# Two batches of edges share one range of 140 nodes in the first graph stage

**Profiler page.** The page is one execution under the profiler, slowest core; times in us unless marked ns, Lnnn a source line. Parts: engine busy times, 40 slices in busy tenths (PEclk is TensorE's granted clock), DMA queues, the critical chain, the costliest instruction groups (busy, mean ns, idle before and its releaser), DMA issues. The chain is left out here.

```text
span 4572.0 us, 69051 instructions
## 1 busy us (share of the span) xinstructions
PE 3934.4 (86%) x21342; PEld 3521.5 (77%) x21342; DVE 1733.2 (38%) x6524; ACT 1026.8 (22%) x2248; POOL 3080.1 (67%) x3233
## 2 busy tenths in 40 slices
PE   2899999999999999997999878888888777787888
PEld 1899999999999999997888766666666666666667
DVE  7334544444434444443666512222222222222222
ACT  3001101011101101111566212222222222222223
POOL 4676777777777777774222477777777777777771
PEclk7555765565656656566999889899989999999999
DMA  6333434343433434343111574444444444444441
GB/s 192 98 107 107 120 117 118 115 120 115 121 115 118 118 115 120 116 121 114 61 49 49 167 211 128 122 129 122 129 122 128 124 128 124 127 125 126 124 128 43
DMA packets 261451, 540.92 MB, mean 118 GB/s; under 512 B 59923, under 2 KB 135119, under 8 KB 261376
## 3 DMA queue, kind: packets, MB, share of 16 engines
q0 software_dynamic: 150672, 417.16, 32.3%
q10 hardware_dynamic: 70936, 75.36, 5.0%
q1 hardware_dynamic: 39768, 47.46, 3.3%
HBM read 480.63 MB, written 59.11 MB: 118 GB/s over the span
## 5 line engine op out<-in xcount | busy, mean ns | idle before, releaser
L785 POOL DMA_INDIRECT ring<-xn,index x1588 | 1506.2, 949 | 515.2 <-issue 471.9
L1959 POOL DMA_INDIRECT ring<-table,index x1516 | 1441.5, 951 | 482.9 <-issue 456.1
L942 PE MATMUL bank<-spare,ring 128*128 128x80 f32 (+2 forms) x6448 | 1520.0, 379 | 156.6 <-DVE spare L1041 82.6
L942 PEld LDWEIGHTS bank<-spare,ring 128*128 128x128 f32 x6448 | 1367.4, 291 | 171.8 <-issue 116.7
L2281 PE MATMUL bank<-ring,acc 128*32 128x264 f32 x3032 | 290.2, 521 | 335.5 <-DMA ring<-table,index 333.9
L2060 ACT ACTIVATE ework<-bank,bn 128x256 f32<-128x256 f32 x800 | 407.8, 560 | 561.4 <-PE bank L2303 379.5
L925 PE MATMUL bank<-cells,wblk 128*128 128x80 f32 x1632 | 503.6, 413 | 1.1 <-DVE acc L1060 1.1
L2281 PEld LDWEIGHTS bank<-ring,acc 128*32 128x32 f32 x3032 | 138.2, 140 | 451.8 <-issue 432.5
L925 PEld LDWEIGHTS bank<-cells,wblk 128*128 128x128 f32 x1632 | 433.4, 325 | 1.2 <-DVE cells L1068 1.2
L925 PE MATMUL bank<-spare,wblk 128*128 128x80 f32 x1600 | 418.0, 357 | 0.0
L1041 DVE TENSOR_SCALAR spare<-cell,scal 128x64 f32<-128x64 f32 (+1 forms) x1612 | 413.4, 338 | 0.1
(11 more groups left out here) (337 smaller groups left out, 3536.0 us busy)
## 6 DMA issues: line engine op xcount, KB each, us to landing
ring<-xn,index POOLq DMA_INDIRECT x1612, 2.8
ring<-table,index POOLq DMA_INDIRECT x1516, 2.8
sums<-acc ACTq DMA_DIRECT2D x101, 132.0 KB, 2.2
counts<-panel ACTq DMA_DIRECT2D x72, 140.0 KB
table<-frow SPq DMA_DIRECT2D x24, 264.0 KB, 3.0
nx<-in_x ACTq DMA_DIRECT2D x24, 256.0 KB
x<-nx ACTq DMA_DIRECT2D x24, 256.0 KB, 3.2
fx<-x SPq DMA_DIRECT2D x24, 256.0 KB
```

Source lines behind the costliest of these rows:

```text
L785: pool.indirect_dma_start(ring[:, m * BT + t, :], None, k.xn_d, bass.IndirectOffsetOnAxis(ap=index[m][:, t:t + 1], axis=0)).then_inc(got[m ...
L942: ins = pe.matmul(part_of(t, win[q][:, h, :]), ring[:, m * BT + q * QUAD + t, h * P:(h + 1) * P], part_of(t, onehot[:, (q * QUAD + t) % HE ...
L1959: pool.indirect_dma_start(ring[:, par * BT + t, :], None, k.table1_d, bass.IndirectOffsetOnAxis(ap=index[par][:, t:t + 1], axis=0)).then_i ...
```

**Old kernel.**

- time, median of 3 runs: 4568.88 us (4561.98 to 4573.68)
- time of the profiled execution: 4573.78 us
- span of its trace: 4572.0 us
- TensorE matmuls busy: 3934.4 us (86%)
- TensorE weight loads busy: 3521.5 us (77%)
- GpSimd busy: 3080.1 us (67%)
- VectorE busy: 1733.2 us (38%)
- ScalarE busy: 1026.8 us (22%)
- mean granted TensorE clock: 0.777

**Task.**

```python
msg = h[edge_src] * edge_norm[:, None]
seg = edge_rel * N + edge_dst
agg = jax.ops.segment_sum(msg, seg, num_segments=R * N)      # R = 8 relations
agg = agg.reshape(R, N, NUM_BASES, SUBMAT_IN)                # 8 blocks of 32
out = jnp.einsum('rnbi,rbio->nbo', agg, weight)
x = x + out
```

**Patch.** Two batches now share one buffer of cells, 140 nodes wide, so there are two buffers in place of four; batch 0 stands alone, then batches 1 and 2, 3 and 4 and so on. The base of every quad is counted from the first quad of its pair. The relation weights are applied, the result added and the cells cleared once for a pair, in every second batch. ScalarE stages the indices of a later batch once the sums of the batch before the current one are done; it does not wait for a weighing for that. The tables of bases and the test that the edges fit the narrow ranges are changed to match, and both buffers lie in memory that served other uses.

```diff
-WINDOW = 80
+WINDOW = 140
+PAIRED = 2 * QUADS
...
+assert H * CELLS <= 512 and H * WINDOW <= 512
...
-            first_of = base_row.rearrange("p (b q u) -> p b q u", q=QUADS, u=QUAD)[:, :, :, 0]
+            first_of = base_row[0:1, 0:BATCHES * BT:QUAD]
+            of_pairs, apart_of = (v[:, QUADS:].rearrange("p (g q) -> p g q", q=PAIRED) for v in (first_of, apart_b))
...
-            st.done(dve.tensor_scalar(k.base16[:], bases[0:1, :, 0], 0.0, float(COLS - P), ALU.max, ALU.min))
+            st.done(dve.tensor_scalar(k.base16[:, 0:1], base_row[0:1, 0:1], 0.0, float(COLS - WINDOW - AHEAD0),
+                                      ALU.max, ALU.min))
...
+            st.done(dve.tensor_scalar(k.base16[:, 1:], of_pairs[:, :, 0], 0.0, float(COLS - WINDOW - AHEAD0),
+                                      ALU.max, ALU.min))
...
+            st.done(dve.tensor_tensor(apart_of, of_pairs, of_pairs[:, :, 0:1].broadcast_to([1, BATCHES // 2, PAIRED]),
                                       ALU.subtract))
...
-        flat = [a.sb(f"cells{m}", [P, size])[:] for m in range(2)] + [k.spare[:, m * size:(m + 1) * size]
-                                                                     for m in range(2)]
+        flat = [k.spare[:, m * size:(m + 1) * size] for m in range(2)]
         cells = [v.rearrange("p (c n) -> p c n", n=WINDOW) for v in flat]
...
-        g_iota, g_hot = (flat[m][:, 0:RELS * P] for m in range(2))
+        g_hots = a.sb("g_hots0", [P, 2, RELS * P])
+        g_iota, g_hot = g_hots[:, 0, :], g_hots[:, 1, :]
...
+        def sums_of(m):
+
+            return (0, 1, 1, 0)[m]
+
+        def ends_pair(m):
+
+            return m % 2 == 1
+
+        def pair_before(m, n):
+
+            return 2 * n + (m - 1) // 2
...
-                act.wait_ge(windowed, STEP0 * j + LAG)
+                act.wait_ge(windowed, STEP0 // 2 * j + LAG // 2 + 1)
...
-                if window:
-                    act.wait_ge(done, b)
                 if gathers and later:
+                    if window:
+                        act.wait_ge(summed, QUADS * b)
                     stage_index(b + 3, (m + 3) % 4)
-                if window:
-                    act.copy(cells[(m - 1) % 4], zero[:].unsqueeze(2).broadcast_to([P, H * RELS, WINDOW])
+                if window and ends_pair(m):
+                    act.wait_ge(done, pair_before(m, n) + 1)
+                    act.copy(cells[sums_of((m - 1) % 4)], zero[:].unsqueeze(2).broadcast_to([P, H * RELS, WINDOW])
                              ).then_inc(cleared, 1)
...
-                return pe.matmul(window_ps[:, h, :], k.wblk[:, h, r, :], cells[m][:, i, :],
+                return pe.matmul(window_ps[:, h, :], k.wblk[:, h, r, :], cells[sums_of(m)][:, i, :],
                                  start=(r == 0), stop=(r == RELS - 1))
...
-            def weigh_ready(b):
+            def weigh_ready(b, g):
                 pe.wait_ge(added, QUADS * b + quads_of(b))
-                if not (isinstance(b, int) and b == 0):
-                    pe.wait_ge(windowed, b)
+                if not (isinstance(g, int) and g == 0):
+                    pe.wait_ge(windowed, g)
 
             def quad(b, m, n, q, beside):
                 if beside and q == BESIDE:
-                    weigh_ready(b - 1)
+                    weigh_ready(b - 1, pair_before(m, n))
...
-                whole = gathers and quads_of(b) == QUADS
+                whole, weighs = gathers and quads_of(b) == QUADS, window and ends_pair(m)
                 for q in range(QUADS):
                     if gathers and q < quads_of(b):
-                        quad(b, m, n, q, window and whole)
+                        quad(b, m, n, q, weighs and whole)
                     if on_chip and mine and p == NORM0 and q == 1:
                         fetch(j)
-                    if window and q == 0 and not whole:
-                        weigh(b - 1, (m - 1) % 4)
+                    if weighs and q == 0 and not whole:
+                        weigh(b - 1, (m - 1) % 4, pair_before(m, n))
...
-            def add_window(b):
+            def add_window(g):
                 _, base = nc.values_load_multi_w_load_instructions(
-                    k.base16[0:1, cols(b, 1)], engines=[dve.engine], min_val=0, max_val=COLS - P - AHEAD0,
-                    skip_runtime_bounds_check_because="a node's number is below N")
-                dve.wait_ge(done, b + 1)
-                if not (isinstance(b, int) and b == 0):
-                    dve.wait_ge(windowed, b)
+                    k.base16[0:1, cols(g, 1)], engines=[dve.engine], min_val=0, max_val=COLS - WINDOW - AHEAD0,
+                    skip_runtime_bounds_check_because="edge_tables clamps every base to 0..COLS-WINDOW-AHEAD0")
+                dve.wait_ge(done, g + 1)
+                if not (isinstance(g, int) and g == 0):
+                    dve.wait_ge(windowed, g)
                 here = k.acc[:, :, cols(base[0] + AHEAD0, WINDOW)]
                 dve.tensor_tensor(here, here, window_ps, ALU.add).then_inc(windowed, 1)
 
-            def add(b, m, q, bases):
-                if q == 0 and not (isinstance(b, int) and b < 4):
-                    dve.wait_ge(cleared, b - 3)
+            def add(b, m, n, q, bases):
+                if q == 0 and ends_pair(m) and not (isinstance(b, int) and b < 3):
+                    dve.wait_ge(cleared, pair_before(m, n))
                 if q or not (isinstance(b, int) and b == 0):
                     dve.wait_ge(added, QUADS * b + q)
-                here = cells[m][:, :, cols(bases[q], NEAR)]
+                here = cells[sums_of(m)][:, :, cols(bases[q], NEAR)]
...
-                    add_window(b - 1)
+                if window and ends_pair(m):
+                    add_window(pair_before(m, n))
...
-                for m in range(4):
+                for m in range(2):
                     dve.memset(cells[m], 0.0).then_inc(g_ready, 1)
                 dve.memset(zero[:], 0.0).then_inc(g_ready, 1)
-                dve.wait_ge(g_ready, 5)
+                dve.wait_ge(g_ready, 3)
```

More of the change, by code:

```diff
@@ L91 @@
 assert LAG + STEP * ROUNDS == BATCHES and LAG + STEP0 * ROUNDS0 == BATCHES
-assert H * CELLS <= 512
+assert H * CELLS <= 512 and H * WINDOW <= 512
 assert len(PARTS) == QUAD and set(n for lo, hi in PARTS for n in range(lo, hi)) == set(range(NEAR))
@@ L281, in edge_tables @@
         size, bound, fits, flags = (a.sb(n, [1, w]) for n, w in
-                                    (("size", HEADS), ("bound", 1), ("fits", 11), ("flags", 3)))
+                                    (("size", HEADS), ("bound", 1), ("fits", 12), ("flags", 3)))
         step, ends = a.sb("step", [P, BATCHES]), a.sb("ends", [1, BATCHES])
-        apart_b, apart_q = a.sb("apart_b", [P, TPAD // BT, QUADS]), a.sb("apart_q", [P, BATCHES])
+        apart_b, apart_q = a.sb("apart_b", [1, BATCHES * QUADS]), a.sb("apart_q", [P, BATCHES])
         part_i, part = a.sb("part_i", [P, 1], I32), k.part
@@ L500, in _ @@
             dve.wait_ge(rows_kept, 4)
-            bases = base_row.rearrange("p (b t) -> p b t", t=BT)
-            first_of = base_row.rearrange("p (b q u) -> p b q u", q=QUADS, u=QUAD)[:, :, :, 0]
+            first_of = base_row[0:1, 0:BATCHES * BT:QUAD]
+            of_pairs, apart_of = (v[:, QUADS:].rearrange("p (g q) -> p g q", q=PAIRED) for v in (first_of, apart_b))
             rows1 = base_row[:, START1:TILES].rearrange("p (b t) -> p b t", t=BT1)
@@ L509, in _ @@
             st.done(dve.tensor_copy(k.quad_base[:], base_row[:, 0:DENSE:QUAD]))
-            st.done(dve.tensor_tensor(apart_b[:], first_of, first_of[:, :, 0:1].broadcast_to([P, TPAD // BT, QUADS]),
+            st.done(dve.tensor_tensor(apart_b[:, 0:QUADS], first_of[:, 0:QUADS],
+                                      first_of[:, 0:1].broadcast_to([1, QUADS]), ALU.subtract))
+            st.done(dve.tensor_tensor(apart_of, of_pairs, of_pairs[:, :, 0:1].broadcast_to([1, BATCHES // 2, PAIRED]),
                                       ALU.subtract))
@@ L543, in _ @@
                                           part[rows, :], ALU.add, ALU.add))
-            st.done(dve.tensor_scalar(k.base[:], apart_b[0:1, :, :].rearrange("p b q -> p (b q)"), 0.0, float(APART0),
-                                      ALU.max, ALU.min))
+            st.done(dve.tensor_scalar(k.base[:], apart_b[:], 0.0, float(APART0), ALU.max, ALU.min))
             real = within[0:1, 0:TILES].rearrange("p (q u) -> p u q", u=QUAD)
@@ L575, in _ @@
             st.done(dve.tensor_reduce(fits[:, 8:9], ends[:], AX, ALU.max))
-            st.then(dve.tensor_reduce(fits[:, 9:10], apart_b[0:1, :, QUADS - 1], AX, ALU.max))
+            at = BT * (BATCHES - 2)
+            st.done(dve.tensor_scalar(fits[:, 11:12], base_row[0:1, at:at + 1], float(COLS - WINDOW - AHEAD0), None,
+                                      ALU.is_le))
+            st.then(dve.tensor_reduce(fits[:, 9:10], apart_b[:], AX, ALU.max))
```

(12 more changed lines are left out.)

**Estimate beforehand.** It took GpSimd's gathers to bound the first graph stage, with at most some 38 us of waits to recover: 4568.9 - 38 + 1 for preparation = about 4532 us, range 4518 to 4554 us 8 times in 10.

**Effect.** Faster: a run takes 0.55% less time than it did.

The kernel took 4544.48 us (median of 6 runs, 4541.14 to 4545.97) against 4570.33 us before (6 runs beside them, 4561.98 to 4573.68). The ratio is 0.9945, with a 95% interval of 0.9932 to 0.9958.

A forecast was written before the change was run, and what follows sets the result against it.

The forecast's parts named there:

- the gathers set the pace: First graph stage: GpSimd's gather per 128-edge tile sets the pace, 1.25 us each, 1985 us for all 1,588.
- about 38 us could come back: First graph stage: at most some 38 us can return, from index waits of 27.5 us and ring-slot waits of 10.7 us.
- Its own other count: First graph stage: all 1,588 gathers need 1985 us at their steady pace but take 2016 us.
- The tail stays: After the last gather of the first graph stage: the tail stays as it was.
- preparation gains perhaps 1 us: Preparation: it gains perhaps 1 us, added to the kernel's time in the sum.
- TensorE gets under the gathers' pace by a lower count of instructions, all at the low clock: First graph stage: 16 weighing instructions a batch bring TensorE from 21.8 to 18.9 us, under the gathers' 20.0, at low clock.
- 0.24 us for an instruction of 140 columns at the low clock: Weighing on TensorE: price estimated from a 256-column instruction's 0.236 us late in the kernel.
- the new staging order helps: First graph stage: the index tile no longer waits for the weighing, so both named waits, 27.5 and 10.7 us, nearly vanish.
- The way to a slower end: First graph stage: bunched weighing, adds waiting on two buffers, 0.5 us a batch, ends near 4581 us; slower by over 0.3%: 0.04.

**Why the prediction was right in the time, and wrong in part of the reason.**

The forecast was 4532 us, 4518 to 4554; it came to 4544.48. The main cause of the gain: in the kernel before, GpSimd's gathers waited 27.5 us for index tiles between 140 and 458 us, because TensorE, held at half its full clock, took longer over a batch than the gathers did (from 200 to 400 us it was busy for 197 us, and 151 gathers went out in place of 161). The last such wait ended at 456.8 us, when the clock of that stage first rose. With two batches weighed together by instructions of 140 columns, the batch without a weighing is short enough at the low clock, and in the other the clock rises; TensorE keeps up, these waits are gone, the last gather starts 26.8 us earlier, and everything behind it moves up. The two profiled executions are 30.0 us apart, 26.7 us of it from the gathers and the rest from a shorter tail; the medians are 25.9 us apart.

**That the gathers set the pace was right.** In the steady part of the stage 320 gathers take 400 us before and after, with TensorE 93% and 78% busy. With seven of the eight relations left out of the weighing the kernel before took 4543.92 us, no less than the change.

**That about 38 us could come back was wrong, a term counted twice.** The sum added 10.7 us of waits for a free slot in the ring to the 27.5 us for the index. There were 35 such waits, 0.31 us each in the mean, the longest of them no more. The gap that every gather has ahead of it is as long: 471.9 us in 1,541 times before, 479.8 in 1,575 after, 0.31 and 0.30 us. So the 10.7 us were the ordinary gap under another name, and no wait at all. In the kernel after the same kind, 3.7 us in 12 times, is still there. Without this term the forecast's sum gives 4542.4 us. Its own other count (2016 us of gathers less 1985 at their steady pace, 31 us) was nearer to the 26.8 measured, and should have been the bound: the gathers of the kernel after run from 100.3 to 2088.3 us, 1988 us.

**"The tail stays" and "preparation gains perhaps 1 us" were small misses.** The tail from the last gather to the routing fell from 28.8 to 25.3 us. TensorE had less left to do there: in the 20 us behind the last gather's start it was busy for 17.05 us before and 13.33 after. The first gather starts 0.5 us later.

**That TensorE gets under the gathers' pace by a lower count of instructions, all at the low clock, is only a part of what happened.** The forecast worked out 18.9 us a batch in place of 21.8, at a clock of 0.50 throughout. The 21.8 was a little high: 151 gathers are 9.4 batches, so the 197 us of TensorE are 20.9 us a batch, against 20.0 of the gathers. The 18.9 rests on 0.24 us for an instruction of 140 columns at the low clock, taken from one of 256 columns in a part of the kernel where the granted clock was 0.93, nearly full; that this price came out was luck. The kernel after shows the price itself, for its first weighings began before its clock rose (start us, us):

```profile
142.31 0.78 PE L946 MATMUL bank<-spare,wblk 128*128 128x140 f32 x2
...
145.04 0.73 PE L946 MATMUL bank<-spare,wblk 128*128 128x140 f32 x2
```

In the 2.73 us between these two starts six instructions of 140 columns and six of sums went by; with the sums at 0.209 us each, 0.246 us are left for one of 140 columns. By that, 72 x 0.209 + 16 x 0.246 = 19.0 us a batch is an estimate for the change at the low clock, 5% under the gathers' 20.0. So the lower count alone might have been enough; no run shows it, for the clock did not stay low. In the kernel after it was 0.83 between 145 and 150 us and 0.62 from 200 to 400 us: at 0.50 in the batches without a weighing, where TensorE was under the gathers' pace even so (busy for 15.60 of the 20 us from 205 to 225), and up in the others.

Two kernels with the same number of weighing instructions a batch as the kernel before, in pairs and with late staging, show what the clock does. With every weighing matmul done twice at 140 columns the clock was 0.71 from 200 to 400 us, there was one index wait of 6.0 us, and the kernel took 0.9968 of the time before; with every one cut into two of 70 columns the clock was 0.50, there were 35.7 us of index waits, and it took 1.0046. So the count does not have to fall for a gain, though with the lower count and the same late staging the ratio was 0.9948; and pairs weighed by narrow instructions, with late staging, lost time. A large enough cut of the count is a way as well: with one relation weighed, at 0.51, all of the gain came.

**That the new staging order helps was right, but it is not a second gain.** Alone it brought 15.4 us: the gathers could run further ahead, and then waited for ring slots (up to 3.8 us at a time) behind a TensorE as slow as before. The pairs alone brought 19.6 us. The two together brought 25.9, not 35.

**The way to a slower end**, that weighings bunch in every second batch and the adds wait for two buffers, did not show in the time of the gathers: after 140 us they wait for nothing longer than 0.3 us. The bunching shows where a weighing is made longer: with every weighing done twice the kernel after took 4551.84 us, its tail 30.8 us in place of 25.3; cut into halves at the low clock and with late staging, it was slower than the kernel before, with index waits of up to 12.9 us where that had 7.5.

**What to carry to other kernels.**

A stage that is bound by one engine at its steady pace can still lose time to another engine while that one is at its low clock; look for the stretch in which the waits lie (here 340 of 2000 us) before the average, and bound the gain by the waits there. A wait that is never longer than the ordinary gap between instructions (0.31 us here) should be taken for that gap. A price taken from a stretch at another clock has to be checked at the clock where it is used. When TensorE is full at its low clock, fewer and wider matmuls are worth a try even where the columns in all hardly change (32 x 80 and 16 x 140 a batch here), and the granted clock of the stretch tells whether it rose.

**What the runs showed of the hardware that was not expected.**

TensorE was busy for 297 of the 300 us from 130 to 430 us in the kernel before, with matmuls and weight loads alike, and its clock stayed at 0.50, the 1.2 GHz level, all that time:

```profile
130.00:430.00 300.00, 297.28 (x1412) 296.86 (x1412) 109.35 (x440) 25.18 (x59) 210.62 (x223) 0.50 0.36 104
```

In the kernel after it was equally full from 130 to 150 us, and the clock was at 1.00, the 2.4 GHz level, from 150 to 180 us, once instructions of 140 columns had come into a stream of 64 to 96:

```profile
130.00:150.00 20.00, 20.00 (x108) 20.00 (x107) 7.12 (x25) 0.20 (x1) 15.15 (x16) 0.58 0.37 106
150.00:180.00 30.00, 29.58 (x256) 29.02 (x254) 19.72 (x68) 5.21 (x10) 22.71 (x24) 1.00 0.37 106
```

"TensorE: Matmul & The Clock Gate" of the Trainium skill says in its section "What's actually happening" that the throttle is the default and that activity releases it. By that rule one would expect the high level in the kernel before too; its trace does not agree for these 300 us, if activity is read as the profile's busy time.

Wide weighings are not the only way up: the kernel before reached 1.00 at 458 us without them. Four instructions of 128 columns, which turn tiles of nodes, had started at 455.86 us; the first four like them, at 281.4 us, had brought no rise. What made the difference is open.

A higher clock is not worth time by itself: the kernel with one relation weighed had the lowest mean clock of all (0.743) and, with the kernel after (0.801), the shortest time, and the one with every weighing done twice the highest (0.834) and 8 us more.
